# The order of the maxima steps in a fused attention and mixture-of-experts layer

## The chip, the cores and the metric

One core of one Trainium2 chip runs the whole layer as one program. The metric is the time of that program on the device in microseconds (us), as the median of several runs. A profiled execution of the kernel before is read beside it.

## The reference, cut to what matters

The input x has 8 batches of 1024 tokens with 256 features. After a layer norm two branches run on the same xn, and both are added to x.

```python
xn = _layernorm(x)
x = x + attn(xn, w_qkv, w_o) + ffn(xn, rw1, rb1, rw2, rb2, ew1, eb1, ew2, eb2)

# attn: 16 heads of 16 features, causal, sequence 1024
scores = einsum('...hqd,...hkd->...hqk', q, k) / sqrt(256)
scores = where(causal, scores, -1e30)
out = softmax(scores) @ v           # then out @ w_o

# ffn: 8 experts, the best 2 of each token, at most 1024 tokens for an expert
h  = relu(einsum('enc,ech->enh', disp, ew1) + eb1)    # 256 -> 1024
eo = einsum('enh,ehc->enc', h, ew2) + eb2             # 1024 -> 256
```

## The kernel before, in words

The first part (to about 442 us) makes the layer norm, q, k and v, the router's choice and the dispatch of tokens to experts. The second part, where the change acts, is a loop over 32 **units**. Unit u is one batch and one group of four heads: u = 4 * batch + group. In the same unit one chunk of 256 dispatched rows goes through its expert.

The softmax needs the maximum of each query's scores before the exponentials are made. So the scores are computed twice. In unit u TensorE makes

- the products **S2** (L1389, `s2_chunk`) of unit u: 128 keys by up to 512 queries. ScalarE reads each from a bank and writes the exponentials `pt` (L871, `exps`). After every four of them TensorE multiplies `pt` by the values (L1410, `av_step`), called AV here.
- the products **S1** (L1291, `s1_chunk`) of unit u + 1: 128 queries by up to 512 keys. VectorE reads each from a bank and keeps only its maximum: a custom operation that adds the causal mask where the tile touches the diagonal (L1110), a plain maximum elsewhere (L1113).

A unit has 12 **steps** of 4 **slots**, one slot for each of the four heads. A slot issues one S2 product, one S1 product, an AV group if it is the fourth of its step, and then some portions of the expert's work. Steps are numbered 0 to 11 and slots 0 to 47 here. S2 products alternate between two banks, and so do S1 products: the S2 product of a slot waits for the exponential of two slots before (semaphore `exp_done`), the S1 product for the maximum of two slots before (`s1_max`).

Two lists of 12 entries set which tile a step makes. STEP2 gives the S2 widths 512, 384, 256, 128, 512, 512, 512, 512, 512, 384, 256, 128. STEP1 gives pairs (query tile of 128, half of the keys), with the S1 widths 128, 256, 384, 512, 512, 128, 512, 512, 512, 512, 384, 256. VectorE also has the four instructions of `attend` (L1176 transpose, L1179 reciprocal, L1182 multiply, L1188 transpose), one in each slot of step 1 (late queries of the unit before) and one in each slot of step 5 (early queries of this unit).

The expert's work of a unit is cut into **portions**, each one TensorE matmul of 256 columns (L1257): H0 to H3 (the first layer, 12 portions each), in some units W0 to W3 (the attention's output projection, 12 portions each; units 1 to 3 and every unit with u mod 4 = 3 have none), S0 and S1 (the second layer, 24 portions each), and T, the transposes of the next chunk (4). After an H part ends, ScalarE applies the bias and relu one slot later (L890, two instructions) and copies the high part `hh` two slots later (L914), each behind the exponential of that slot in ScalarE's queue; GpSimd then subtracts to get the low part `hl` (L719), which sets `h_split`. The S0 portion with number 6r waits for the `hl` of Hr; S0:18 is the first that needs H3.

`plan(u)` decides how many portions a slot gets. It prices ScalarE's and VectorE's work in each slot from the widths (VectorE: `0.5 + 2.9 * n1 / 256`, and 4.5 more in the slots of `attend`), takes the larger as the slot's wanted length, subtracts what TensorE already has there, and raises a common level until all portions of the unit have a place. `schedule(u)` then hands the portions out in the order H0, H1, H2, H3, W, S0, T, S1. Nothing in it looks at how many slots lie between the end of H3 and S0:18.

Of the kernel before, what the change touches and what calls it, by code (L numbers as in the profile page):

```python
# [39 lines left out]
def layer_kernel(nc, x, w_qkv, w_o, rw1, rb1, rw2, rb2, ew1, eb1, ew2, eb2, out):  # L40
# [32 lines left out]
    with ctx:  # L73
# [240 lines left out]


        STEP2 = [(0, k) for k in range(4)] + [(1, k) for k in range(8)]
        STEP1 = [(q, 0) for q in range(4)] + [(4, 0), (4, 1), (5, 0), (6, 0), (7, 1), (7, 0), (6, 1), (5, 1)]
        NS = 12
        DIAG = [s for s, (c, kt) in enumerate(STEP2) if P * kt >= 512 * c]

# [7 lines left out]
        def widths(slot):  # L328

            s, j = slot // HG, slot % HG  # L330
            qt, kc = STEP1[s]
            n2 = [512 * (c_ + 1) - max(P * k_, 512 * c_) for c_, k_ in STEP2]
# [624 lines left out]
        def _(dve):  # L957
# [143 lines left out]
            def reduce(u, s, j, par, pair):  # L1101

                qt, kc = STEP1[s]
                nk = 512 if kc < qt // 4 else P * (qt % 4 + 1)
# [146 lines left out]
        def _(pe):  # L1251
# [33 lines left out]
            def s1_chunk(u, s, j, g, pair):  # L1285

                qt, kc = STEP1[s]
                nk = P * (qt % 4 + 1) if kc == qt // 4 else 512
# [252 lines left out]
```

## Time and profile before

| | us |
|---|---|
| median of 3 runs (1818.73 to 1820.6) | 1820.44 |
| the profiled execution, its own time | 1822.64 |
| its span, first to last instruction | 1820.9 |
| busy: TensorE / VectorE / ScalarE / GpSimd | 1723.1 / 1383.9 / 1158.0 / 824.9 |

TensorE is busy in 95% of the span. Its matmuls are pipelined and their ends are modelled, so two that follow each other overlap in the rows; what a matmul costs TensorE is the distance from its start to the start of the next one. The cost of a wait is read the same way: that distance, less what it is at the same place where nobody waits.

### The profile page before, as it was taken

The numbers are of one execution on the slowest core, as the hardware profiler recorded it, in microseconds if no ns is written. First come the engines' busy times: TensorE is split into PE (matmuls) and PEld (weight loads), VectorE is DVE, ScalarE is ACT, GpSimd is POOL, SyncE is SP. The second block draws the span as 40 slices with busy tenths as digits, with TensorE's granted clock in tenths as the row PEclk, the third lists the DMA queues.
The fourth block names the chain that finished last, engine by engine and source line by source line (L and its number), as shares of the span: only waits on it lengthen the run. The fifth ranks groups of instructions, "written<-read, shape, count | busy, mean of one in ns | idle before, by whom it ended". The sixth has DMA issues, their size and how long they took to land.

```text
span 1820.9 us, 35681 instructions
## 1 busy us (share of the span) xinstructions
PE 1723.1 (95%) x12065; PEld 1101.4 (60%) x12065; DVE 1383.9 (76%) x4047; ACT 1158.0 (64%) x2425; POOL 824.9 (45%) x822
## 2 busy tenths in 40 slices
PE   5995999997899999999999999999999999999996
PEld 3874777775355566556555655665565556555654
DVE  5663777776578888888888888788888888887871
ACT  3552545454566777677677767776777777677774
POOL 5452555556333444354344344543544443444443
PEclk9997999998799999999999999999999999999998
DMA  9568555544343445454645544453545445444512
GB/s 317 179 181 207 174 166 158 161 137 135 75 92 65 89 82 102 74 98 80 114 78 91 100 74 89 76 109 68 100 83 106 80 91 100 72 91 74 82 38 35
DMA packets 158598, 196.76 MB, mean 108 GB/s; under 512 B 26619, under 2 KB 133507, under 8 KB 158288
## 3 DMA queue, kind: packets, MB, share of 16 engines
q1 hardware_dynamic: 134192, 172.63, 41.7%
q0 software_dynamic: 24224, 21.85, 8.0%
q8 instruction: 96, 1.57, 0.4%
q14 instruction: 86, 0.70, 0.1%
HBM read 112.80 MB, written 93.91 MB: 114 GB/s over the span
## 4 chain that ended last, share of the span: by engine, by line
PE 61%; DVE 3%; ACT 3%; issue 2%; DMA 2%; SPq 1%; POOL 0%; DVEq 0%; ACTq 0%; POOLq 0%
PE bank L1257 19%; PE bank L1389 15%; PE bank L1410 14%; PE bank L1291 12%; DVE bank L1110 2%; DMA xd<-disp 1%; ACT pt L871 1%; ACT hf L890 1%; PE bank L1416 1%; SPq L463 1%; DVE eo L1224 1%; DMA attc<-att 1%; ACT w2h L796 1%; SPq L546 0%; PE bank L1468 0%
## 5 line engine op out<-in xcount | busy, mean ns | idle before, releaser
L871 ACT ACTIVATE pt<-bank 128x512 f32<-128x512 f32 (+3 forms) x1536 | 746.2, 493 | 403.0 <-PE bank L1389 376.1
L1110 DVE CUSTOM_DVE_ANT_0 bank<-bank,causal 128x128 f32<-128x128 f32 (+3 forms) x1024 | 502.3, 498 | 188.2 <-PE bank L1291 174.8
L1389 PE MATMUL bank<-qs,ks 98*128 98x512 bf16 (+3 forms) x1536 | 520.2, 339 | 12.5 <-ACT pt L871 7.8
L1291 PE MATMUL bank<-ks,qs 96*128 96x512 bf16 (+3 forms) x1536 | 504.5, 331 | 14.0 <-DVE mxA L1110 7.2
L1113 DVE TENSOR_REDUCE mxB<-bank 128x1 f32<-128x512 f32 x512 | 348.9, 688 | 48.3 <-PE bank L1291 41.1
L1410 PE MATMUL bank<-pt,vh 128*32 128x512 f32 (+3 forms) x3072 | 329.3, 501 | 10.2 <-POOL pt L697 10.2
L1389 PEld LDWEIGHTS bank<-qs,ks 98*128 98x128 bf16 x1536 | 148.9, 97 | 307.6 <-ACT pt L871 218.6
L697 POOL TENSOR_SCALAR_AFFINE_SELECT pt<-pt 128x512 f32<-128x512 f32 x256 | 168.9, 660 | 365.9 <-ACT pt L871 365.9
L719 POOL TENSOR_TENSOR hl<-hf,hh 128x512 fp32r<-128x512 f32 x128 | 163.6, 1278 | 134.3 <-ACT hh L914 134.3
L1291 PEld LDWEIGHTS bank<-ks,qs 96*128 96x128 bf16 x1536 | 150.4, 99 | 49.2 <-DVE mxA L1110 17.7
L1257 PE MATMUL bank<-w2h,hl 128*128 128x256 f32 x512 | 177.6, 347 | 0.0
L1257 PE MATMUL bank<-dTh,w1h 128*128 128x256 f32 x512 | 171.3, 335 | 0.5 <-ACT hf L890 0.4
L1257 PE MATMUL bank<-w2h,hh 128*128 128x256 f32 x512 | 168.7, 329 | 2.1 <-POOL hl L719 1.4
L1257 PE MATMUL bank<-w2l,hh 128*128 128x256 f32 x512 | 170.0, 332 | 0.0
L726 POOL DMA_INDIRECT out_dram<-eo,tok x64 | 101.6, 1587 | 122.7 <-issue 120.4
L1257 PE MATMUL bank<-dTh,w1l 128*128 128x256 f32 x512 | 156.7, 306 | 0.0
L1257 PE MATMUL bank<-dTl,w1h 128*128 128x256 f32 x512 | 155.4, 304 | 0.0
L1410 PEld LDWEIGHTS bank<-pt,vh 128*32 128x32 f32 x3072 | 60.6, 108 | 122.8 <-issue 76.7
L822 ACT ACTIVATE hT<-bank,biasT 128x512 f32<-128x512 f32 x128 | 84.8, 686 | 60.6 <-PE bank L1263 60.6
L838 ACT ACTIVATE qst<-bank 128x512 bf16<-128x512 f32 x64 | 37.9, 593 | 118.9 <-PE bank L1263 118.8
L1257 PEld LDWEIGHTS bank<-w2h,hh 128*128 128x128 f32 x512 | 97.9, 191 | 18.6 <-POOL hl L719 2.0
L1257 PEld LDWEIGHTS bank<-w2h,hl 128*128 128x128 f32 x512 | 98.2, 192 | 17.4
(156 smaller groups left out, 3172.4 us busy)
## 6 DMA issues: line engine op xcount, KB each, us to landing
qk_parts<-qst SPq DMA_DIRECT2D x64, 384.0 KB, 2.6
ks<-qk_parts SPq DMA_DIRECT2D x192, 128.0 KB, 4.4
qs<-qk_parts SPq DMA_DIRECT2D x192, 128.0 KB, 7.1
v_ones<-vst SPq DMA_DIRECT2D x64, 256.0 KB, 3.4
wstage<-in_L_ffn_ew_dram SPq DMA_DIRECT2D x16, 1024.0 KB, 8.9
vh<-v_ones SPq DMA_DIRECT2D x32, 512.0 KB, 3.7
disp<-fill SPq DMA_DIRECT2D x8, 1088.0 KB, 11.8
xd<-disp SPq DMA_DIRECT2D x32, 272.0 KB, 8.4
```

Of the source, the lines that this page charges most:

```text
L697: nc.gpsimd.affine_select(out=pt[s % 2][:, :, 0:P], in_=pt[s % 2][:, :, 0:P], compare_op=ALU.is_ge, fill=0.0, base=0, pattern=[[0, HG], [1 ...
L719: nc.gpsimd.tensor_tensor(hl[:, 2 * r:2 * r + 2, :], hf[r % 2][:, :, :], hh[:, 2 * r:2 * r + 2, :].bitcast(F32), ALU.subtract).then_inc(h_ ...
L726: nc.gpsimd.indirect_dma_start(out=outf, out_offset=bass.IndirectOffsetOnAxis(ap=tok[u % 2][:, r:r + 1], axis=0), in_=eo[r][:, :], in_offs ...
L822: nc.scalar.activation(hT[:, m, :], ringG[(14 * p + m) % 4][:, :], ACT.Relu, bias=biasT[:, RB + m:RB + m + 1]).then_inc(g_act, 1)
L838: nc.scalar.activation(qst[k][:, 0, :], ringG[(14 * p + 10 + k) % 4][:, :], ACT.Copy).then_inc(b1_done, 1)
L871: nc.scalar.activation(pt[s % 2][:, j, 0:nq], bS2[j % 2][:, 0:nq], ACT.Exp, scale=RS).then_inc(exp_done, 1)
L1110: nc.vector.tensor_tensor_reduce(bank, bank, causal[:, 512 - nk:512], 1.0, LOWEST, ALU.add, ALU.max, accum_out=dst).then_inc(s1_max, 1)
L1113: nc.vector.tensor_reduce(dst, bank, AX, ALU.max).then_inc(s1_max, 1)
L1257: return mm(dst, a, b, start=(first and t == 0), stop=(last and t == 2))
L1291: o = mm(bank[:, 0:nk], qs[g][0:KR, qt // 4, j, P * (qt % 4):P * (qt % 4 + 1)], ks[g][0:KR, kc, j, 0:nk], start=True, stop=True)
L1389: o = mm(bank[:, 0:nq], ks[g][0:KR + MROWS, kt // 4, j, P * (kt % 4):P * (kt % 4 + 1)], qs[g][0:KR + MROWS, c, j, q0 - 512 * c:512], start ...
L1410: o = mm(bAV[c][32 * j:32 * j + 32, q0 - 512 * c:512], vh[g % 2][:, kt, j, :], pt[s % 2][:, j, 0:nq], start=(kt == 0), stop=True, tile_pos ...
```

## The change

One list is given another order. Its entries, the number of instructions and the arithmetic stay as they are.

```diff
-        STEP1 = [(q, 0) for q in range(4)] + [(4, 0), (4, 1), (5, 0), (6, 0), (7, 1), (7, 0), (6, 1), (5, 1)]
+        STEP1 = [(q, 0) for q in (3, 2, 1, 0)] + [(q, 0) for q in (4, 5, 6, 7)] + [(q, 1) for q in (7, 6, 5, 4)]
```

The S1 widths of steps 0 to 11 become 512, 384, 256, 128, 512, 512, 512, 512, 512, 384, 256, 128, the same as those of S2. Since `plan` reads the widths, it hands out the portions anew: in a unit without W parts the count of the first slot of each step goes from 3, 5, 2, 4, 2, 4, 2, 2, 2, 3, 2, 2 (steps 0 to 11) to 2, 6, 2, 3, 2, 7, 2, 2, 2, 2, 1, 2. SyncE's queue is the same, row for row.

TensorE around S0:18 in unit 1 (`qs1`, `ks1` are the S2 operands of unit 1, `w2h` and `hh` those of the second layer). Before, this is in step 6, slot 25:

```order
L1389 MATMUL bank2<-qs1,ks1 128x512 [waits exp_done]
L1291 MATMUL bank0<-ks2,qs2 128x512 [waits s1_max]
L1257 MATMUL bank6<-w2h,hh 128x256
L1257 MATMUL bank6<-w2l,hh 128x256
L1389 MATMUL bank3<-qs1,ks1 128x512 [waits exp_done]
L1291 MATMUL bank1<-ks2,qs2 128x512 [waits s1_max]
L1464 MATMUL bank4<-ident,mxA0 16x128 [waits s1_max,den_ready]
L1257 MATMUL bank6<-w2h,hl 128x256
L1257 MATMUL bank6<-w2h,hh 128x256 [waits h_split]
```

Now it is in step 5, slot 22:

```order
L1389 MATMUL bank2<-qs1,ks1 128x512 [waits exp_done]
L1291 MATMUL bank0<-ks2,qs2 128x512 [waits s1_max]
L1257 MATMUL bank6<-w2l,hh 128x256
L1257 MATMUL bank6<-w2h,hl 128x256
L1257 MATMUL bank6<-w2h,hh 128x256
L1257 MATMUL bank6<-w2l,hh 128x256
L1257 MATMUL bank6<-w2h,hl 128x256
L1257 MATMUL bank6<-w2h,hh 128x256 [waits h_split]
L1257 MATMUL bank6<-w2l,hh 128x256
```

Each slot of step 5 but the last holds seven portions instead of four, and the wait for `h_split` stands in the third of them.

ScalarE in the same unit, from the relu of H3 (`hf1`) on. Before, H3 ends in slot 17, and the relu stands behind the exponential of slot 18:

```order
L871 ACTIVATE pt0<-bank2 128x512 [waits s2_ready]
L890 ACTIVATE hf1<-bank7,ebias 128x256 [waits f_ready,h_split,expert_bias_ready]
L890 ACTIVATE hf1<-bank7,ebias 128x256
L871 ACTIVATE pt0<-bank3 128x512 [waits s2_ready]
L914 ACTIVATE hh<-hf1 128x512 [waits f_act]
L871 ACTIVATE pt1<-bank2 128x512 [waits s2_ready,av_done]
```

Now H3 ends in slot 20, the relu stands behind the exponential of slot 21, and the copy behind that of slot 22:

```order
L871 ACTIVATE pt1<-bank3 128x512 [waits s2_ready]
L890 ACTIVATE hf1<-bank7,ebias 128x256 [waits f_ready,h_split,expert_bias_ready]
L890 ACTIVATE hf1<-bank7,ebias 128x256
L871 ACTIVATE pt1<-bank2 128x512 [waits s2_ready]
L914 ACTIVATE hh<-hf1 128x512 [waits f_act]
L871 ACTIVATE pt1<-bank3 128x512 [waits s2_ready]
```

So from the end of H3 to S0:18 there were eight slots, and there are two.

VectorE in step 5 of the same unit, the maxima and `attend` of the early queries. Before:

```order
L1110 ISA bank0,mxB0<-bank0,causal 128x128 [waits s1_ready]
L1110 ISA mxB0 128x1
L1176 STREAM_TRANSPOSE den<-bank4 128x512 [waits att_done,av_done]
L1110 ISA bank1,mxB0<-bank1,causal 128x128 [waits s1_ready]
L1110 ISA mxB0 128x1
L1179 RECIPROCAL rsum<-den 128x16 [waits den_ready]
```

And now:

```order
L1113 TENSOR_REDUCE mxB0<-bank0 128x1 [waits s1_ready]
L1176 STREAM_TRANSPOSE den<-bank4 128x512 [waits att_done,av_done]
L1113 TENSOR_REDUCE mxB0<-bank1 128x1 [waits s1_ready]
L1179 RECIPROCAL rsum<-den 128x16 [waits den_ready]
L1113 TENSOR_REDUCE mxB0<-bank0 128x1 [waits s1_ready]
L1182 TENSOR_TENSOR den<-den,rsum 128x16x16 [waits den_ready]
```

The maxima beside `attend` in step 5 went from 128 to 512 columns; in step 1 they went from 256 to 384.

## Rows read from the trace of the kernel before

**Rows 1.** Windows: us, busy of each engine (instructions), granted clock, DMA share, GB/s.
```profile
442.00:511.00 69.00, 50.26 (x302) 23.64 (x303) 37.98 (x116) 32.57 (x71) 31.61 (x31) 0.78 0.34 73
633.00:1723.00 1090.00, 1075.23 (x7969) 644.08 (x7968) 903.75 (x2608) 775.98 (x1691) 479.67 (x469) 1.00 0.49 88
```

**Rows 2.** Waits of TensorE, 633 to 1723 us: total us, times, longest.
```profile
PE bank L1389 <- ACT pt L871: 5.5, 8, 0.7
PE bank L1291 <- DVE mxB L1113: 3.8, 6, 0.6
```

**Rows 3.** Groups of VectorE by shape, 633 to 1723 us: busy, mean ns, idle before.
```profile
L1113 DVE TENSOR_REDUCE mxB<-bank 128x1 f32<-128x512 f32 x416 | 284.3, 688 | 38.0 <-PE bank L1291 32.0
L1110 DVE CUSTOM_DVE_ANT_0 bank<-bank,causal 128x512 f32<-128x512 f32 x208 | 144.4, 701 | 37.1 <-PE bank L1291 36.6
...
L1176 DVE STREAM_TRANSPOSE den<-bank 128x512 f32<-128x512 f32 x52 | 37.0, 712 | 0.1
```

**Rows 4.** Timeline of TensorE, unit 11, steps 5 and 6: start, length.
```profile
946.87 0.28 PE L1257 MATMUL bank<-w2h,hl 128*128 128x256 f32 x1
947.17 0.39 PE L1389 MATMUL bank<-qs,ks 98*128 98x512 bf16 x1
947.40 0.22 PE L1291 MATMUL bank<-ks,qs 96*128 96x128 bf16 x1
947.55 1.07 PE L1410 MATMUL bank<-pt,vh 128*32 128x512 f32 x8
948.55 0.39 PE L1389 MATMUL bank<-qs,ks 98*128 98x512 bf16 x1
948.77 0.38 PE L1291 MATMUL bank<-ks,qs 96*128 96x512 bf16 x1
948.81 0.47 PE L1257 MATMUL bank<-w2h,hh 128*128 128x256 f32 x1
949.11 0.28 PE L1257 MATMUL bank<-w2l,hh 128*128 128x256 f32 x1
949.23 0.39 PE L1389 MATMUL bank<-qs,ks 98*128 98x512 bf16 x1
```

**Rows 5.** Timeline of ScalarE, unit 14: relu, exponential, high copy.
```profile
1066.46 0.83 ACT L890 ACTIVATE hf<-bank,ebias 128x256 f32<-128x256 f32 x2
1067.46 0.60 ACT L871 ACTIVATE pt<-bank 128x512 f32<-128x512 f32 x1 [0.16 <-PE bank L1389]
1067.95 0.62 ACT L914 ACTIVATE hh<-hf 128x512 fp32r<-128x512 f32 x1
```

**Rows 6.** Timeline of GpSimd, unit 14: two of its low-part subtractions.
```profile
1058.95 1.28 POOL L719 TENSOR_TENSOR hl<-hf,hh 128x512 fp32r<-128x512 f32 x1 [1.51 <-ACT hh L914]
...
1068.66 1.27 POOL L719 TENSOR_TENSOR hl<-hf,hh 128x512 fp32r<-128x512 f32 x1 [1.29 <-ACT hh L914]
```

**Rows 7.** Timeline of TensorE, unit 0: an S0 portion that waits for a low part.
```profile
503.08 0.39 PE L1257 MATMUL bank<-w2h,hh 128*128 128x256 f32 x1 [0.55 <-POOL hl L719]
```

**Rows 8.** Timeline of TensorE, units 11 and 14: S1 products that wait for VectorE.
```profile
936.01 0.28 PE L1389 MATMUL bank<-qs,ks 98*128 98x256 bf16 x1
936.66 0.34 PE L1291 MATMUL bank<-ks,qs 96*128 96x384 bf16 x1 [0.37 <-DVE mxA L1110]
...
1061.64 0.28 PE L1389 MATMUL bank<-qs,ks 98*128 98x256 bf16 x1
1062.05 0.34 PE L1291 MATMUL bank<-ks,qs 96*128 96x384 bf16 x1
1062.58 0.28 PE L1389 MATMUL bank<-qs,ks 98*128 98x256 bf16 x1
1062.70 0.33 PE L1291 MATMUL bank<-ks,qs 96*128 96x384 bf16 x1
...
1086.23 0.34 PE L1389 MATMUL bank<-qs,ks 98*128 98x384 bf16 x1
1087.20 0.39 PE L1291 MATMUL bank<-ks,qs 96*128 96x512 bf16 x1 [0.64 <-DVE mxB L1113]
```

**Rows 9.** Timeline of VectorE, unit 14: the multiply of attend, and a maximum of 384.
```profile
1059.07 1.45 DVE L1182 TENSOR_TENSOR den<-den,rsum 128x256 f32<-128x256 f32 x1
...
1063.22 0.57 DVE L1110 CUSTOM_DVE_ANT_0 bank<-bank,causal 128x384 f32<-128x384 f32 x1
...
1072.50 0.42 DVE L1182 TENSOR_TENSOR den<-den,rsum 128x256 f32<-128x256 f32 x1
```

## The prediction

> **What bounds the kernel now.** I read the windows first. From 633 to 1723 us lie 26 whole units, 41.9 us each; TensorE is busy 1075 of 1090 us at a granted clock of 1.00, VectorE 904, ScalarE 776 [rows 1]. The reader is to see there that VectorE has a fifth of its time to spare and TensorE nearly none. Busy rows of TensorE overlap, though, so I then read its timeline, from start to start [rows 4]. A slot with two 512-wide products and two portions runs 948.55 to 949.23, 0.68 us: S2 0.22, S1 0.04, first portion 0.30, second 0.12, with nothing between. So TensorE issues back to back, and each further portion costs 0.12. The list of waits says the same: 5.5 us behind exponentials and 3.8 behind plain maxima [rows 2]. This list is short of the truth, since a modelled end hides part of a wait: 1061.64 to 1062.05 is 0.41 where 1062.58 to 1062.70 is 0.12, and no wait is shown [rows 8]. Compared start to start in this way, all waits of units 1 to 30 come to about 1.1 us a unit by my reading, some 31 us. That is all that a smoother order could win in the long stretch.
>
> **The change, part by part.** The work is the same: same products, same widths, same portions. S1 products of 128 columns in front of a portion, the one place where a narrow product fails to hide what follows, are as many as before. TensorE's own sum stays; what changes is who waits.
>
> *Matched widths.* VectorE is no longer given 512 columns beside a 128-wide exponential. This is the point of the change, but neither engine is the bound here, so it pays only through waits that go.
>
> *Waits that go.* In units with u mod 4 = 2 the S1 product of slot 38 waits for VectorE, which has T, an S0 result and 512-wide maxima together: 1086.23 to 1087.20 is 0.97, about 0.17 without a wait, so 0.80 [rows 8]. Now S0 ends at slot 29, T at 32, and step 9 has 384-wide maxima; the wait goes: 7 x 0.80 = 5.6 us. In step 2 the S1 product of slot 10 waits 0.29 in such units and 936.01 to 936.66 less 0.12 = 0.53 in units with u mod 4 = 3 and in units 1 to 3 [rows 8]. The cause is the multiply of `attend`: 1.45 us at 1059.07, 0.42 at 1072.50; at 1058.95 a GpSimd subtraction had just begun [rows 6, 9]. If it goes, 7 x 0.29 + 9 x 0.53 = 6.8 us. A small wait for ScalarE in step 5 of the latter units (946.87 to 947.17, 0.30 instead of 0.12 [rows 4]) is worth 6 x 0.18 = 1.1. Sum: 13.5 us.
>
> *The wait that comes.* In the nine units without W that still make S1 products (1, 2, 3, 7, 11, 15, 19, 23, 27) H3 ends in slot 20 and S0:18 stands in slot 22. Count from the start of S2 in slot 22. TensorE comes to S0:18 after 0.22 + 0.04 + 0.30 + 4 x 0.12 = 1.04 [rows 4]. ScalarE: the relu of slot 21 (0.83 [rows 5]) ends about when the next exponential can start, so it costs nothing; that exponential starts at about 0.4 (the product takes 0.39 [rows 4]), the copy 0.49 later (1067.46 to 1067.95 [rows 5]), GpSimd's subtraction 0.71 after that (1068.66 [rows 6]) and takes 1.27 [rows 6]: 2.87, and with 0.05 for the signal 2.9. TensorE stands for 2.9 - 1.04 = 1.9 us. The same wait shows in unit 0, with 0.55 of it as idle time [rows 7]. In-order queues leave no way round. TensorE is the bound, so nothing gives it back: 9 x 1.9 = 17.1 us. From below: if the copy could start 0.5 earlier, 1.4 each, 12.6; from above, if the relu is late by as much, 21.6. I take 17.1, since every term has its row.
>
> *VectorE beside `attend`.* Step 5 now holds four 512-wide maxima, 4 x 0.69 = 2.75, and `attend`, about 0.71 + 0.25 + 0.42 + 0.71 = 2.1 (the reciprocal is an estimate, the second transpose taken like the first) [rows 3, 9]: 4.9 us. TensorE has 3 x (0.68 + 5 x 0.12) + 0.22 + 0.31 + 1.00 = 5.4 us (AV 947.55 to 948.55, S1 before it 0.31 by its 512 columns) [rows 4]. The seven portions cover it. Step 1: 4 x 0.57 + 2.1 = 4.4 against 3 x (0.17 + 0.03 + 0.25 + 5 x 0.12) + 1.43 = 4.6. But VectorE enters it late: step 0 gives it 4 x 0.70 and 0.55 for the late maxima against about 3.3 of TensorE [rows 3], and the end of the unit before leaves it the S1 result. I take 0.13 us a unit, 4 us. In the light slots at the end two slots must cover a maximum's whole way: for 384 columns 0.52 (1062.70 to 1063.22), 0.57 and a signal of 0.06 [rows 8, 9], 1.15, against 2 x 0.57: even. With one portion and 256 columns (step 10 of the nine units) it is about 0.96 against 0.70: 0.25 each, 2 us. Sum 6 us; bounds 0 and 15.
>
> *Unit 0* (442 to 511 us, clock 0.78 [rows 1]) has no portions until slot 33. Steps 2 and 3 get narrower maxima, about 1.6 us less; step 5 gets 4 x 0.69 beside `attend` instead of 4 x 0.29, 1.6 more. Zero, give or take 2. In the first part the six maxima of a block lie beside a TensorE that never idles: zero.
>
> **Sum:** 17.1 - 13.5 + 6 = +9.6 us. The profiled execution ran 1822.64, which would become 1832.2; on the median of 1820.44 it is **1830 us**.
>
> **The rivals.** *A, the multiply stays blocked or gets worse.* Now the multiply of step 1 would start about 1.3 us after the S2 product of slot 6 and GpSimd's subtraction about 1.55 after it: a margin of 0.1 to 0.4, and VectorE's lateness eats into it. If GpSimd is first, 1.03 us more falls on VectorE (1.45 - 0.42 [rows 9]) in 23 units, and a step 2 of shorter slots has to bear it: the 6.8 us above aren't won and some 0.3 more is lost in each, 14 us together: 1844. For it: the margin is small and repeats alike in all units. Against it: the order of starts is VectorE first. The Trainium skill, "SBUF — State Buffer", "Who interferes with whom", says that whoever issues first holds the shared pair of ports for its whole instruction while the other fully blocks. By that rule one start decides between 1830 and 1844; the trace agrees with it, 1.45 us behind a GpSimd start 0.12 earlier.
>
> *B, the smoother order wins more.* The small waits of all steps shrink, as the widths match: if 25 of the 31 us went and the new ones beyond S0:18 stayed at 2, it were 17.1 - 25 + 2 = -6: 1814.5. Halfway (19 us gone, 2 new) it is 1820.5. Against it: 7 us of the 31 are ScalarE's weight copies in step 2 of units with u mod 4 = 0, which the change doesn't touch.
>
> *C, the wait for H3 is not there,* because ScalarE runs ahead. Then 1813. The order of both queues speaks against it.
>
> **Chances.** Forecast (1825 to 1835) 0.5; A (1838 to 1848) 0.25; B halfway (1817 to 1824) 0.15; B in full or C (under 1816.8) 0.07; above 1848 0.03. A measurement here can tell about 0.2% (3.6 us) from no change. Faster 0.07, same 0.15, slower 0.78. Range 1820 to 1845.
>
> **What would show it.** Right: in units 7 and 11 a gap of about 1.9 us before an S0 portion in step 5, released by `hl` (GpSimd L719), nine times; no 0.8 wait in step 9 of units 6, 10, 14; multiply at 0.42 in step 1. A: the multiply at 1.4 in step 1 and waits of 0.5 or more before S1 products of slots 9 and 10. Wrong altogether: step 5 longer than 5.5 us in units with W parts too, VectorE being the bound there, or S0:18 without a gap.

## The result and the profile after

| | us |
|---|---|
| before, median of 4 runs (1818.73 to 1822.17) | 1820.52 |
| after, median of 4 runs (1876.12 to 1886.93) | 1880.61 |
| ratio, with its 95% interval | 1.0331 [1.0307, 1.0355] |
| span of the profiled execution, before / after | 1820.9 / 1878.0 |

The change makes the kernel 3.3% slower. The forecast was 1830 us, with a range up to 1845: the sign was right and the loss was about six times as large.

The head of the page of the kernel after, span, engines and the granted clock by slices:

```profile
span 1878.0 us, 35681 instructions
...
PE 1754.0 (93%) x12065; PEld 1110.3 (59%) x12065; DVE 1385.0 (74%) x4047; ACT 1161.4 (62%) x2425; POOL 820.5 (44%) x822
...
PEclk9997999997899999999999999999999999999998
```

The instruction counts are as before, and VectorE and ScalarE have the same busy time within 4 us. TensorE's busy time grew by 31 us for the same matmuls, so some of them ran slower. The rest of the 57 us is idle time by the modelled ends. The windows below are whole units, from the start of their first S2 product to the next unit's. They are units 8, 9, 10 and 11 of the kernel after, in the columns of [rows 1]: length, busy time of TensorE, of its weight loads, of VectorE, ScalarE and GpSimd (each with its count of instructions), granted clock, DMA share, GB/s:

```profile
820.00:862.10 42.10, 41.51 (x311) 24.77 (x307) 34.09 (x103) 30.59 (x67) 20.77 (x21) 1.00 0.47 77
862.10:905.90 43.80, 42.83 (x322) 26.00 (x319) 34.10 (x102) 29.71 (x64) 16.97 (x18) 1.00 0.57 104
905.90:947.08 41.18, 41.18 (x311) 24.78 (x307) 33.90 (x102) 29.01 (x63) 15.81 (x17) 1.00 0.49 79
947.08:995.26 48.18, 43.89 (x298) 24.52 (x295) 36.91 (x103) 30.58 (x66) 19.45 (x20) 0.93 0.45 84
```

The four kinds of unit (u mod 4 = 0, 1, 2, 3) fare differently, and this is where the time is found. Their mean lengths over units 4 to 30, with those of the first four units, worked out from the starts of their first products:

| units | before | after | difference x count |
|---|---|---|---|
| 0 | 68.8 | 69.9 | +1.2 |
| 1, 2, 3 | 40.7, 40.7, 40.9 | 42.3, 43.9, 48.2 | +12.2 |
| u mod 4 = 0 | 42.23 | 42.19 | -0.03 x 7 = -0.2 |
| u mod 4 = 1 | 42.35 | 44.40 | +2.05 x 7 = +14.4 |
| u mod 4 = 2 | 41.94 | 41.24 | -0.70 x 7 = -4.9 |
| u mod 4 = 3 (7 to 27) | 41.09 | 46.85 | +5.76 x 6 = +34.6 |

They add up to 57.2 us, against 57.1 between the spans. The 1.2 us of unit 0 can't be put down to the change. In this unit the granted clock stands at 0.50 for 30.7 us before and for 37.5 us after, and the last kernel below, with the old order and the old portions in unit 0, has 37.5 us of it too and took 71.1 us there. The list of TensorE's waits after, 633 to 1782 us (total, times, longest), names what it stands for; [rows 2] are its counterpart:

```profile
PE bank L1291 <- DVE mxB L1113: 14.9, 7, 2.5
PE bank L1257 <- POOL hl L719: 10.4, 6, 1.7
PE bank L1291 <- DVE mxB L1110: 4.9, 7, 1.2
PE bank L1410 <- POOL pt L697: 4.2, 3, 1.9
...
PE bank L1416 <- DMA xd<-disp: 2.6, 4, 1.2
```

Four things stand behind these rows: one that was forecast and three that were not.

**1. S0:18 waits for `hl` in step 5.** TensorE, unit 11 (start, length, idle before it and its releaser, as in [rows 4]):

```profile
966.70 0.28 PE L1257 MATMUL bank<-w2h,hl 128*128 128x256 f32 x1
968.71 0.39 PE L1257 MATMUL bank<-w2h,hh 128*128 128x256 f32 x1 [1.73 <-POOL hl L719]
...
969.59 1.45 PE L1410 MATMUL bank<-pt,vh 128*32 128x512 f32 x8
970.97 0.61 PE L1389 MATMUL bank<-qs,ks 98*128 98x512 bf16 x1
```

From 966.70 to 968.71 are 2.01 us where a portion takes 0.12: 1.89 of waiting, forecast as 1.9. ScalarE and GpSimd in the same place, the relu, the exponential, the copy `hh` and the subtraction:

```profile
965.41 0.83 ACT L890 ACTIVATE hf<-bank,ebias 128x256 f32<-128x256 f32 x2
966.20 0.60 ACT L871 ACTIVATE pt<-bank 128x512 f32<-128x512 f32 x1
966.70 0.62 ACT L914 ACTIVATE hh<-hf 128x512 fp32r<-128x512 f32 x1
```

```profile
967.39 1.26 POOL L719 TENSOR_TENSOR hl<-hf,hh 128x512 fp32r<-128x512 f32 x1 [5.00 <-ACT hh L914]
```

**2. TensorE's clock falls after the wait.** The last rows of TensorE above already show it: the first S2 product of step 6 takes 0.61 us and not 0.39, and the AV group 1.45 where [rows 4] has 1.07. Windows of one microsecond, same columns, the granted clock third from the end:

```profile
969.00:970.00 1.00, 1.00 (x8) 0.28 (x11) 0.30 (x1) 0.52 (x2) 0.00 (x0) 1.00 1.04 132
970.00:971.00 1.00, 1.00 (x9) 0.03 (x2) 1.00 (x2) 0.59 (x2) 0.33 (x1) 0.57 0.91 109
971.00:972.00 1.00, 1.00 (x7) 0.64 (x4) 0.01 (x1) 0.32 (x1) 0.95 (x1) 0.50 1.05 182
972.00:973.00 1.00, 1.00 (x5) 0.45 (x4) 0.69 (x1) 0.87 (x3) 0.13 (x1) 0.50 0.26 57
973.00:974.00 1.00, 1.00 (x6) 0.73 (x5) 0.65 (x1) 1.00 (x2) 1.00 (x1) 0.72 0.21 49
```

The engine stood for 2 us, worked again, and then ran at 0.50, the lower level of 1.2 GHz, for 3.4 us. In the profiled execution of the kernel after this comes eleven times in units 1 to 30: four times behind the wait of step 5, six times behind that of step 8 (point 3), once in unit 21. In the kernel before it never comes between 515 and 1766 us. What one costs: units 1 and 2 have the same work and the same wait for `hl`; unit 1 keeps its clock and takes 42.3 us, unit 2 loses it once and takes 43.9. That is 1.6 us each, about 18 us in all. The number of falls is that of one execution. The four executions have mean clocks of 0.965 to 0.971 (the slowest the lowest, 1886.93 us, the fastest the highest, 1876.12), and one fall more or less moves this mean by about 0.001 (1.7 us of 1878).

**3. The copy `tok` is held in step 8 of units with u mod 4 = 3.** VectorE and GpSimd of unit 11, start and length:

```profile
977.94 3.24 DVE L1194 COPY tok<-xd 128x2 uint32<-128x2 uint32 x1
```

```profile
977.08 1.55 POOL L726 DMA_INDIRECT out_dram<-eo,tok  x1 [2.93 <-issue]
978.10 3.04 POOL L691 TENSOR_TENSOR w1l<-wstage,w1h 128x512 fp32r<-128x512 f32 x2
```

And TensorE, whose next S1 product waits for the maximum that stands behind the copy:

```profile
979.57 0.39 PE L1389 MATMUL bank<-qs,ks 98*128 98x512 bf16 x1
982.49 0.39 PE L1291 MATMUL bank<-ks,qs 96*128 96x512 bf16 x1 [2.53 <-DVE mxB L1113]
```

The copy moves two numbers in each partition. It took 3.24 us, from just before the two subtractions of the next batch's first-layer weights until just after them. In the seven units 3, 7, ... 27 it takes 2.04 to 3.25 us. In the kernel before, the seven copies between 800 and 1100 us had a median of 0.16 and a maximum of 0.40 (`tok`: min/median/max in ns):

```profile
L1194 DVE COPY tok<-xd x7: 157/159/401, 836.7 to 1088.3; 128x2 uint32<-128x2 uint32 x7
```

Three moves meet here. T ends in slot 28 of these units instead of 32, and the copy with it. The four subtractions follow the end of H3 (L769) and moved from slots 21 to 27 to slots 24 to 30. S0 ends in slot 25 instead of 29, so its indirect DMA now stands in GpSimd's queue ahead of the last two subtractions, which run as soon as it is through. Before, all four were done ahead of it:

```profile
946.95 5.21 POOL L691 TENSOR_TENSOR w1l<-wstage,w1h 128x512 fp32r<-128x512 f32 x4
956.83 1.54 POOL L726 DMA_INDIRECT out_dram<-eo,tok  x1 [4.67 <-issue]
```

The Trainium skill, "SBUF — State Buffer", "Who interferes with whom", says that a VectorE copy can need the port pair that it shares with GpSimd, and that whoever issues first holds it for its whole instruction. By the starts of the rows the trace does not agree: the row of the copy starts 0.16 us before that of the subtractions, and it is the copy that waits, for two instructions in a row. The measurement decides; whether the starts of the rows are the order of issue is not shown here.

**4. GpSimd's queue stands in units with u mod 4 = 1.** GpSimd in unit 9:

```profile
893.29 1.19 POOL L711 DMA_DIRECT2D out_dram<-wob  x1 [11.05 <-DMA out_dram<-wob]
...
898.73 1.65 POOL L726 DMA_INDIRECT out_dram<-eo,tok  x1 [2.08 <-DMA out_dram<-wob]
899.80 1.89 POOL L704 TENSOR_TENSOR attl<-attc,atth 128x512 fp32r<-128x512 f32 x1
901.04 1.82 POOL L697 TENSOR_SCALAR_AFFINE_SELECT pt<-pt 128x512 f32<-128x512 f32 x2
```

S0 ends in slot 33 of these units instead of 37, so its indirect DMA (L726, the experts' rows into the output) stands four slots earlier in GpSimd's queue. It has to wait until the output rows that `wob` adds have landed; the causal masks of the exponentials (L697) and the subtraction for `attl` queue behind it. TensorE's AV group in step 10 waits for the late mask, in units 5, 9 and 21 (idle time 0.97 to 1.92 us):

```profile
902.33 0.85 PE L1410 MATMUL bank<-pt,vh 128*32 128x384 f32 x8 [0.97 <-POOL pt L697]
```

In units 13, 17, 25 and 29 the same queue does harm in another way. The subtraction for `attl`, right behind the DMA, falls on the copy `tok` in slot 39, which takes 1.53 to 1.72 us, and the S1 product of slot 41 waits for the maximum behind the copy (idle time 1.06 to 1.20 us). VectorE, GpSimd and TensorE of unit 17:

```profile
1247.88 1.53 DVE L1194 COPY tok<-xd 128x2 uint32<-128x2 uint32 x1
```

```profile
1247.48 1.90 POOL L704 TENSOR_TENSOR attl<-attc,atth 128x512 fp32r<-128x512 f32 x1
```

```profile
1250.66 0.28 PE L1291 MATMUL bank<-ks,qs 96*128 96x256 bf16 x1 [1.06 <-DVE mxB L1110]
```

So point 4 is two waits with one source, the earlier place of the indirect DMA.

### The profile page after: what moved, and what is told of

It reads as the page before. It is cut to its first block, busy times and chain, and to the rows that moved or that the text cites. A ratio compares the mean times of both kernels' runs of the same rounds, so it can differ in the third digit from the quotient of the medians.

```text
span 1878.0 us, 35681 instructions
## 1 busy us (share of the span) xinstructions
PE 1754.0 (93%) x12065; PEld 1110.3 (59%) x12065; DVE 1385.0 (74%) x4047; ACT 1161.4 (62%) x2425; POOL 820.5 (44%) x822
## 4 chain that ended last, share of the span: by engine, by line
PE 53%; DMA 5%; DVE 4%; ACT 3%; issue 3%; SPq 2%; POOL 1%; DVEq 0%; POOLq 0%; ACTq 0%
PE bank L1257 16%; PE bank L1389 12%; PE bank L1410 12%; PE bank L1291 11%; DMA out_dram<-wob 3%; DMA xd<-disp 2%; SPq L463 1%; DVE tok L1194 1%; ACT pt L871 1%; ACT hf L890 1%; DVE bank L1110 1%; DVE mxB L1113 1%; ACT w2h L796 1%; SPq L546 1%; PE bank L1416 1%
## 5 line engine op out<-in xcount | busy, mean ns | idle before, releaser
L1110 DVE CUSTOM_DVE_ANT_0 bank<-bank,causal 128x512 f32<-128x512 f32 (+3 forms) x1024 | 503.1, 499 | 196.0 <-PE bank L1291 175.6
L1389 PE MATMUL bank<-qs,ks 98*128 98x512 bf16 (+3 forms) x1536 | 525.8, 342 | 9.7 <-ACT pt L871 5.5
L1291 PE MATMUL bank<-ks,qs 96*128 96x512 bf16 (+3 forms) x1536 | 511.8, 336 | 24.5 <-DVE mxB L1113 14.9
L1410 PE MATMUL bank<-pt,vh 128*32 128x512 f32 (+3 forms) x3072 | 335.1, 509 | 12.7 <-POOL pt L697 12.7
L697 POOL TENSOR_SCALAR_AFFINE_SELECT pt<-pt 128x512 f32<-128x512 f32 x256 | 166.9, 659 | 317.0 <-ACT pt L871 300.9
L1257 PE MATMUL bank<-w2h,hh 128*128 128x256 f32 x512 | 177.5, 347 | 17.3 <-POOL hl L719 17.1
L726 POOL DMA_INDIRECT out_dram<-eo,tok x64 | 101.9, 1591 | 176.2 <-DVE eo L1224 85.1
L1257 PE MATMUL bank<-dTh,w1l 128*128 128x256 f32 x512 | 173.6, 339 | 0.0
L1257 PE MATMUL bank<-w2h,hl 128*128 128x256 f32 x512 | 171.9, 336 | 0.0
L1257 PE MATMUL bank<-dTh,w1h 128*128 128x256 f32 x512 | 161.7, 316 | 0.7 <-ACT hf L890 0.4
L1257 PEld LDWEIGHTS bank<-w2l,hh 128*128 128x128 f32 x512 | 99.6, 195 | 14.3 <-issue 1.2
```

The lines of the kernel that those rows point to most:

```text
L697: nc.gpsimd.affine_select(out=pt[s % 2][:, :, 0:P], in_=pt[s % 2][:, :, 0:P], compare_op=ALU.is_ge, fill=0.0, base=0, pattern=[[0, HG], [1 ...
L726: nc.gpsimd.indirect_dma_start(out=outf, out_offset=bass.IndirectOffsetOnAxis(ap=tok[u % 2][:, r:r + 1], axis=0), in_=eo[r][:, :], in_offs ...
L1110: nc.vector.tensor_tensor_reduce(bank, bank, causal[:, 512 - nk:512], 1.0, LOWEST, ALU.add, ALU.max, accum_out=dst).then_inc(s1_max, 1)
L1257: return mm(dst, a, b, start=(first and t == 0), stop=(last and t == 2))
L1291: o = mm(bank[:, 0:nk], qs[g][0:KR, qt // 4, j, P * (qt % 4):P * (qt % 4 + 1)], ks[g][0:KR, kc, j, 0:nk], start=True, stop=True)
L1389: o = mm(bank[:, 0:nq], ks[g][0:KR + MROWS, kt // 4, j, P * (kt % 4):P * (kt % 4 + 1)], qs[g][0:KR + MROWS, c, j, q0 - 512 * c:512], start ...
```

## The experiments

Each of the ten kernels ran beside the kernel before on the same chip, in three groups on three chips; ratios are to that (medians of before: 1821.09, 1823.26 and 1823.28 us). The kernel after was measured in a group of its own, beside a before of 1820.52, with the ratio 1.0331. So the distance of an experiment from it is read from the two ratios, where 0.001 is 1.8 us.

### Order alone, portions alone

The first kernel has the new order of S1, but `plan` reads the old widths, so every portion stays in the slot it had before. The second is its mirror: the old order with the portions of the new one.

```diff
+        PLAN1 = [(q, 0) for q in range(4)] + [(4, 0), (4, 1), (5, 0), (6, 0), (7, 1), (7, 0), (6, 1), (5, 1)]
...
-            qt, kc = STEP1[s]
+            qt, kc = PLAN1[s]
```

> The new order of the maxima steps, with the portions handed out by the old widths, so in exactly the slots of the kernel before. My theory: the loss is not in the order of the S1 products but in where the portions went, so this runs at 1808 to 1824 us: no wait at S0:18 in step 5 (S0:18 is in slot 25 again), none of the 2 to 3 us waits of step 8, no wait of an AV group in step 10, granted clock 1.00 from 515 us on. The rival, that 512-wide maxima beside attend overload VectorE in step 5, has its place here in full, since only four portions cover step 5: 1850 us or more, with waits of TensorE for maxima in slots 22 to 26 of all units.

Measured: 1819.85 us, 0.999 [0.9973, 1.0006], and no fall of the clock in units 1 to 30. Unit 11, 40.35 us instead of 48.18:

```profile
929.09:969.44 40.35, 40.00 (x298) 23.44 (x294) 34.37 (x103) 30.00 (x66) 19.90 (x20) 1.00 0.51 100
```

> The old order of the maxima steps, with the portions handed out by the new widths (seven in each of three slots of step 5, T at slot 28 or 32). My theory: nearly the whole loss is here, 1860 to 1885 us, with the wait of 2 us at S0:18 in the nine units without W and the waits of step 8 in the units with u mod 4 = 3. The rival (order): within 0.5% of the kernel before, 1812 to 1830.

Measured: 1879.6 us, 1.0331 [1.0299, 1.0363]. Its waits, where the two large ones of the kernel after stand again (its lines are one further down):

```profile
PE bank L1292 <- DVE mxB L1114: 23.6, 12, 2.5
PE bank L1258 <- POOL hl L720: 11.3, 6, 1.9
```

What follows: by the medians, matching the widths neither costs nor wins a measurable time. The whole loss comes from where the portions went. In the profiled executions units 1 to 30 are 4.6 us shorter with the new order alone, 4.1 of them in the six units with u mod 4 = 3 from 7 on (40.41 us instead of 41.09), while unit 0 is 1.1 longer. A gain of this size lies inside the interval, which reaches down to 0.9973.

### Taking the wait of step 5 away, by room and by work

In the nine units without W, this kernel takes three portions from each of the slots 20 to 22 and gives one to each of nine later slots, so that S0:18 comes when `hl` is there.

```diff
+            if not any(k[0] == "W" for k in parts) and 0 < u < U - 1:
+                for slot in (20, 21, 22):
+                    fill[slot] -= 3
+                for slot in (24, 25, 26, 28, 29, 30, 32, 33, 34):
+                    fill[slot] += 1
```

> The changed kernel, but in the nine units without W that make S1 products, slots 20 to 22 get four portions instead of seven and the nine left over go to slots 24 to 26, 28 to 30 and 32 to 34, one each. S0:18 moves from slot 22 to slot 26. My theory: the wait at S0:18 (2.0 us, nine times) goes, with the four falls of the clock that follow it (about 1.5 us each): 24 us less than the changed kernel. T ends in slot 30 instead of 28, so the copy of step 8 meets GpSimd's subtractions of w1 elsewhere; if those waits stay, 1852 to 1860 us, if they go too, 1832 to 1845. The rival, that VectorE is then the bound in step 5 of these units (4.9 us of work beside 4.3 of TensorE): 0.6 us given back in each, 5 us in all.

Measured: 1838.79 us, 1.0098 [1.0081, 1.0114], so 42 of the 60 us are gone. No fall of the clock is left in units 1 to 30. The edit also moves the end of S0 from slot 25 back to 29, so that all four subtractions stand ahead of its DMA again, and the copy `tok` takes 0.16 us: step 8 of units with u mod 4 = 3 goes from 7.2 to 4.0 us. So this kernel took away three costs and not one. It brought a wait of its own, the first portion of part S1, in slot 30, behind VectorE's reading of the result of S0 (`eo`):

```profile
PE bank L1262 <- DVE eo L1226: 5.4, 6, 0.9
```

That is idle time in six units. From start to start the wait is about 1.0 us, and it comes in all nine units without W.

The next kernel keeps the place of S0:18 and fills the wait instead: 14 more matmuls of 256 columns in front of it, in the nine units and in unit 31 as well (140 in all), which has no such wait. They go into the unused half of S0's bank and begin a new sum there. The expectation below says that the output stays the same; it does not, the result of S0 changes, and the kernel's time is read for the clock alone.

```diff
+                        if k == "S0" and i == 18 and g == NG - 1 or k == "S0" and i == 18 and 0 < u < NG:
+                            for _ in range(14):
+                                mm(dst[:, C:2 * C], hh[:, 0, P * r:P * (r + 1)], w2h[:, 0:C], start=True, stop=True,
+                                   skip_group_check=True)
```

> The changed kernel with 14 more matmuls of 256 columns (1.7 us) ahead of S0:18 in the nine units without W that make S1 products; they write to the unused half of the bank, and the output is the same. TensorE works in the time in which it waited. My theory: the granted clock falls for 3.4 us in four of these units only because TensorE stood still there, so the falls after step 5 of units 2, 3, 11 and 23 are not seen, and the time is 3 to 9 us less than that of the changed kernel in spite of the added work. The rival, that the clock has nothing to do with that wait: the falls stay, and the time is the same or up to 3 us longer.

Measured: 1871.76 us, 1.0283 [1.026, 1.0306], 9 us less than the kernel after. The added matmuls are useless, S0:18 comes no earlier, and yet the time falls. The four falls after step 5 of units 2, 3, 11 and 23 are gone. Behind step 8 five of six are left (that of unit 27 is gone), and the one in step 10 has moved from unit 21 to unit 13. One microsecond each in unit 11 of this kernel, behind the wait of step 8:

```profile
971.00:972.00 1.00, 0.00 (x0) 0.00 (x0) 1.00 (x4) 0.00 (x0) 0.38 (x1) 1.00 0.00 0
972.00:973.00 1.00, 0.27 (x2) 0.25 (x3) 1.00 (x3) 0.00 (x0) 0.00 (x0) 0.99 0.15 48
973.00:974.00 1.00, 1.00 (x6) 0.63 (x4) 0.94 (x3) 0.00 (x0) 0.00 (x0) 0.50 0.71 238
```

Of the 8.6 us between the two spans, 5.8 lie ahead of unit 1, where the edit doesn't act: unit 1 begins at 506.90 instead of 512.71 us, with a granted clock of 0.84 instead of 0.73 from 442 to 512 us; no run tells why. Units 1 to 30 are 4.5 us shorter, and what follows is 1.7 us longer, where unit 31 has the added matmuls. So the total does not show the price of a fall, and the units have to. Unit 2 takes 42.37 us instead of 43.93, unit 11 takes 46.62 instead of 48.18, with the copy `tok` at 3.23 and 3.24 us. That is 1.56 us for the one fall that each lost. Unit 1, which had no fall to lose, takes 42.35 us instead of 42.30. In units 3 and 23 less is won, 0.28 and 0.12 us, since the clock falls behind step 8 there for 6.8 us instead of 3.4. What follows: a fall of the clock has a price of its own beside the wait ahead of it, 1.6 us here.

### The copy and the subtractions

The first try moved the subtractions of the weights to later slots, 30 to 36.

```diff
-                    w = slot - SCHEDULE[u][1]["H3"] - 4
+                    w = slot - 30
```

> The changed kernel, but GpSimd's four subtractions of the next expert's w1 stand at slots 30, 32, 34 and 36 in units with u mod 4 = 3, instead of 24, 26, 28 and 30; nothing else moves. In the changed kernel VectorE's copy of tokens at the T part (slot 29) took 3.24 us in unit 11 beside two such subtractions in a row, and TensorE then waited 2.5 us for a maximum. My theory: the subtractions hold the copy; then step 8 of units 3, 7, ... 27 falls from 7.1 to about 3.6 us, the clock no longer falls there, and the time is 18 to 26 us less than that of the changed kernel: 1855 to 1863. The rival, that the indirect DMA issued by GpSimd at slot 27 (its descriptors) holds the copy: it stays where it was, the copy stays long, and the time is that of the changed kernel within 4 us. The wait at S0:18 stays in both.

Measured: 1895.2 us, 1.0387 [1.0368, 1.0406], 0.6% or 10 us slower than the kernel after. The expectation had the wrong sign, because a place in the program is not a time on GpSimd. Its queue has no mask to make in steps 4 to 7, so it ran ahead to the indirect DMA, and now all four subtractions lay behind that. Unit 11, VectorE and then GpSimd:

```profile
980.67 4.45 DVE L1194 COPY tok<-xd 128x2 uint32<-128x2 uint32 x1
```

```profile
979.81 1.55 POOL L726 DMA_INDIRECT out_dram<-eo,tok  x1 [6.83 <-issue]
980.84 4.25 POOL L691 TENSOR_TENSOR w1l<-wstage,w1h 128x512 fp32r<-128x512 f32 x3
```

The failed try is a good measurement: three subtractions in a row, and the copy takes 4.45 us; two, and it took 3.24. With none behind the DMA it is short: in units 1 and 2 of the kernel after the copy starts 0.86 us behind the start of the DMA's row, as in unit 11, and takes 0.17 us. The second try puts them ahead of the DMA, in slots 24 to 26.

```diff
-                    if g == NG - 1 and b + 1 < B and 0 <= w < 8 and w % 2 == 0:
-                        low_w(b + 1, w // 2, w1_hi, w1_split, w1h, w1l)
+                    if g == NG - 1 and b + 1 < B and 0 <= w < 3:
+                        for i in ((0,), (1,), (2, 3))[w]:
+                            low_w(b + 1, i, w1_hi, w1_split, w1h, w1l)
```

> The changed kernel, but in units with u mod 4 = 3 GpSimd makes its four subtractions of w1 at slots 24, 25, 26 and 26, all ahead of the indirect DMA of S0 at slot 27. In the changed kernel two of them stood behind that DMA, one after the other, and VectorE's copy at T took 3.24 us in unit 11; with three behind it (e5_w1_low_late) the same copy took 4.45. My theory: the copy waits for every subtraction that GpSimd has in a row; with none behind the DMA it takes 0.2 us, step 8 of units 3, 7, ... 27 falls from 7.1 to 3.6 to 3.9 us with its six falls of the clock, and the time is 20 to 26 us less than that of the changed kernel: 1855 to 1861. The rival, that the indirect DMA's own work on GpSimd holds the copy and the subtractions only come after it: the copy stays above 1 us, 1870 or more. The wait at S0:18 and the clock falls behind it stay in both.

Measured: 1857.86 us, 1.0189 [1.0169, 1.0209], 1.4% or 26 us less than the kernel after by the ratios, and 23.4 by the two spans. Unit 11, VectorE and then GpSimd:

```profile
973.26 0.15 DVE L1195 COPY tok<-xd 128x2 uint32<-128x2 uint32 x1
```

```profile
968.86 3.83 POOL L691 TENSOR_TENSOR w1l<-wstage,w1h 128x512 fp32r<-128x512 f32 x3 [1.54 <-ACT w1h L797]
972.83 1.55 POOL L726 DMA_INDIRECT out_dram<-eo,tok  x1
```

The copy now falls into the indirect DMA's row and is not held by it, so it was the subtractions that held it. Step 8 of these units goes from 7.17 to 3.62 us (mean of units 7 to 27), 3.55 x 7 = 25 us with the falls in it. The five falls left are those behind step 5 of units 2, 3, 11 and 23 and one in unit 21.

### GpSimd's queue in units with u mod 4 = 1

This kernel issues GpSimd's share of S0 nine slots after its end instead of two, in units with u mod 4 = 1 alone, so that the masks stand ahead of it.

```diff
-                    for k in after(u, slot, "S", 2):
+                    for k in after(u, slot, "S", 9 if g == 1 and b and slot < 47 else 2):
```

> The changed kernel, but in units with u mod 4 = 1 (from unit 5 on) GpSimd issues the indirect DMA of S0 in slot 42 instead of slot 35. In the changed kernel this DMA stands in GpSimd's queue until the added rows of W2 have landed, and the masks of steps 9 and 10 stand behind it, so that an AV group waits in step 10. My theory: these seven units fall from 44.4 to about 42.4 us, the clock fall in step 10 of unit 21 goes, and the time is 12 to 16 us less than that of the changed kernel: 1865 to 1869. The rival, that the length of these units comes from VectorE with its maxima in step 9 and 10: no more than 3 us less.

Measured: 1876.67 us, 1.0292 [1.0277, 1.0307]. The total missed the 1865 to 1869 that were expected. The cause was right: in unit 9 the mask now stands ahead of the DMA, and the unit took 42.7 us instead of 43.8. The copy `tok` of these units is back at 0.16 to 0.24 us too, and no wait of step 10 above 0.3 us is left.

```profile
902.48 0.63 POOL L697 TENSOR_SCALAR_AFFINE_SELECT pt<-pt 128x512 f32<-128x512 f32 x1 [1.10 <-ACT pt L871]
903.34 1.65 POOL L726 DMA_INDIRECT out_dram<-eo,tok  x1 [0.23 <-issue]
```

Over the seven units the mean goes from 44.40 to 42.82, 11 us. But the total fell by less, by 0.4% or 7 us by the ratios and by 2.6 us between the spans. The clock fell 14 times instead of 11: units 7, 19 and 27 now lose it behind the wait of step 5, unit 7 behind that of step 8 as well, and unit 21 no longer does. The mean of the units with u mod 4 = 3 rose from 46.85 to 47.91, 6 us for the six; in unit 7 a part of that is the copy `tok`, 3.24 us instead of 2.04. These are two executions, and the number of falls changes from one to the next. The mean clocks of the four executions are 0.965 to 0.966 here and 0.965 to 0.971 in the kernel after.

With this edit and that of step 5 together:

> The changed kernel with the four portions of the third experiment (e3_step5_four) in the nine units and the late indirect DMA of e6_scatter_late. My theory, that these are separate waits in separate units: 1838.8 less 12 to 16, so 1822 to 1827 us, still no faster than the kernel before, since widths that match win next to nothing. The rival (matched widths are worth something once the waits are gone): under 1815.

Measured: 1827.94 us, 1.0027 [1.0011, 1.0042], one us above what was expected, and no fall of the clock in units 1 to 30. Units with u mod 4 = 1 take 42.81 us and those with u mod 4 = 3 take 41.64. So with the clock steady the edit of GpSimd's queue is worth the difference between the two ratios 1.0098 and 1.0027, 0.7% or 13 us (10 us by the lengths of the seven units). Of the loss of the change 0.3% is left; the wait for `eo` shown above is the largest new one in it, about 1.0 us in each of nine units.

### The good part alone

In units with u mod 4 = 2 the change wins. These two kernels keep the new portions there and the old ones elsewhere, the first with the new order of S1, the second with the old.

```diff
-            qt, kc = STEP1[s]
+            qt, kc = (STEP1 if u % NG == 2 and u > 3 else PLAN_OLD)[s]
```

> The new order of the maxima steps; the portions by the old widths in all units but those with u mod 4 = 2 from unit 6 on, which take them by the new widths. My theory: those seven units are the only ones in which the change wins (41.2 instead of 41.9 us each, the wait at T in step 9), the others stay as in e1_order_only: 5 us less than that kernel, 1813 to 1817 us, ratio to the kernel before 0.995 to 0.998. The rival, that the gain is given back in the next unit, whose first steps start earlier against the loads: 1818 to 1822.

Measured: 1818.07 us, 0.9968 [0.9957, 0.998]. The ratio is in the range that was expected, the time one us above it.

> The kernel before, with the maxima steps in its own old order; only the portions of units with u mod 4 = 2 from unit 6 on are handed out by the new widths. My theory: the win of e8_mixed (0.9968) owes nothing to the order of the maxima steps, it is the T part moved away from the 512-wide maxima of step 9 in seven units: 41.0 instead of 41.9 us each, 4 to 7 us in all, ratio 0.996 to 0.998. The rival, that the win needs matched widths: ratio 0.999 to 1.001.

Measured: 1818.91 us, 0.9968 [0.9955, 0.9981]. Unit 10 of this kernel, 41.02 us:

```profile
887.54:928.56 41.02, 41.02 (x311) 24.82 (x307) 33.48 (x101) 28.82 (x63) 15.82 (x17) 1.00 0.48 79
```

Both are 0.3% faster than the kernel before, so the win does not need the new order of S1. In the second the mean of the seven units goes from 41.94 to 41.03, which is 6.4 us; in the first it goes to 41.24, 4.9 us. The medians fall by 4.4 and 5.2 us.

## Why the prediction was wrong

The sign was right and the size was wrong: +60 us by the medians against +9.6. The wait that was forecast makes up 17 of the 57 us between the spans. In no term of the sum were 45 us: 18 of the clock, 15 of the copy `tok` and 13 of GpSimd's queue. Two steps failed: TensorE's own sum was taken as fixed, and the moved parts T and S0 were followed only to the waits that they had caused before. By its own steps:

- **"TensorE's own sum stays": failed.** The instructions stayed, but the clock did not. Eleven falls at about 1.6 us are 18 us; the kernel that only filled the wait of step 5 shows that they have a price apart from it, 1.56 us in units 2 and 11. The prediction took the clock of 1.00 of [rows 1] as given for a kernel in which TensorE would stand for 2 us nine times.
- **The wait at S0:18: right.** 1.9 us forecast and 1.89 measured in unit 11, with the releaser that was named. Nine of them, 17 us.
- **"Now S0 ends at slot 29, T at 32 ... the wait goes": right for u mod 4 = 2, and the other units weren't looked at so.** The S1 wait of 0.80 is gone there, and the kernel with the portions alone keeps the win. But the prediction moved T and S0 to other slots and counted only who had waited for them before. It did not follow what the moved steps issue into the queues of VectorE and GpSimd. The copy `tok` of T met GpSimd's subtractions in units with u mod 4 = 3: step 8 is 3.55 us longer there, and less the falls behind it (six of 1.6 over seven units) about 15 us. GpSimd's DMA of S0 came ahead of the masks and beside the copy in units with u mod 4 = 1: 14.4 us, 12.8 without the one fall.
- **VectorE beside `attend`, +6: the lengths right, the term not shown.** Step 5 is 5.37 us in units with u mod 4 = 1 and 2 against the 5.4 forecast for seven portions, and step 1 is 4.73 against 4.6. No S1 product waits in step 5, so the seven portions cover VectorE. No run measures the 0.13 us a unit by themselves; units with u mod 4 = 0, in which no wait was forecast to go, kept their 42.2 us.
- **Rival A, the blocked multiply: did not come.** The rows of `attend`'s multiply before and after:

```profile
L1182 DVE TENSOR_TENSOR den<-den,rsum 128x256 f32<-128x256 f32 x52 | 42.7, 822 | 0.0
```

```profile
L1182 DVE TENSOR_TENSOR den<-den,rsum 128x256 f32<-128x256 f32 x52 | 21.7, 417 | 0.0
```

VectorE comes first now, as the prediction read the starts: in step 1 of the units with u mod 4 = 1, 2 and 3 the row of the multiply starts 0.3 us ahead of GpSimd's and takes 0.42 us. The margin was as thin as the prediction said, 0.1 to 0.4. It saved VectorE 21 us, of which TensorE saw little: the units with u mod 4 = 2 won 0.70 us where the forecast had 0.80 + 0.29 less 0.13.
- **Rivals B and C: did not come.** The kernel with the new order alone is B without its side effects. It won nothing that the medians can tell, and 4.6 us in units 1 to 30 of the profiled execution, where B in full had 25. The wait for H3 is there.
- **Unit 0:** +1.2 us, within the forecast of zero give or take 2, and not to be put down to the change, as said above.

The measured terms together: 17 (S0:18) + 15 (the copy) + 12.8 (GpSimd's queue) + 17.6 (clock) - 4.9 (u mod 4 = 2) + 1.2 (unit 0) = 58.7, against 57.1 between the spans. Smaller terms are left out on both sides, such as the waits for the load of `xd` (2.6 us of idle time) and what the nine units without W win in step 2.

What stays open: which wait is followed by a fall. In the kernel after unit 11 has one behind step 5 and unit 7 has none, with the same wait; the kernel that only moved GpSimd's share of S0 has one in unit 7 too. The kernel with the old order and the new portions loses its clock in unit 1, where the kernel after keeps it. No run here isolates what decides. Small waits such as 1.2 us for the load of `xd` in unit 7 were not tried by themselves.

## What to carry to other kernels

When a rule or a table moves a piece of work, follow every instruction that it brings with it through each queue it enters, and ask there what it now stands ahead of and what it now runs beside. Two of the losses, 28 of the 57 us, came through the queue of an engine that has much time to spare (GpSimd, 44% busy). A planner that balances widths without a distance from producer to consumer can put both ends of a dependency two slots apart. And where TensorE is the bound and runs without a pause, price a new wait of about 2 us at up to its length plus what the clock takes after it, here 1.6 us more.

## What was not expected of the hardware

- A VectorE copy of two elements in each partition was held for as long as GpSimd made 128x512 subtractions one behind the other: 0.15 to 0.17 us beside an indirect DMA alone, 3.24 with two subtractions, 4.45 with three. Its row starts 0.16 to 0.17 us ahead of theirs in the last two cases. In unit 13 of the kernel that filled the wait of step 5 it starts 0.76 us ahead and is held too, for 2.69 us.
- One wait of 2 us in a stretch where TensorE is otherwise never idle can be followed by 3.4 us at a granted clock of 0.50, which begins when the engine is already at work again: in unit 11 work begins at 968.71 and the clock of 970 to 971 us is 0.57, so it fell at about 970.1. Filling the wait with useless matmuls took the fall away and shortened units 2 and 11 by 1.56 us each.
- With one wait taken away, other waits cost a clock: 11 us won in seven units, 6 of them given back in units that the edit did not touch. How much of this was the edit and how much the spread between executions is open.
